# A two-layer attention and expert kernel: some of the first attention's exponentials are made on VectorE by a polynomial, its values pair each head's next ready bank, and the attention programs are written out

## The chip, the cores and the metric

The kernel runs on one core of a Trainium2 chip. The metric is the device time of one execution in microseconds (us): the median over several executions. Engines are named as in the profile: PE is TensorE (PEld its weight loads), DVE is VectorE, ACT is ScalarE, POOL is GpSimd, and SP queues most of the DMA transfers.

## The reference

The input x has 4096 rows of 256. Two layers follow each other; each is an attention and a mixture of 8 experts, and each half adds to x.

```python
x = x + attn_a(layernorm(x))      # 16 heads of 16, rope, full attention over 4096
x = x + ffn(layernorm(x))         # 8 experts, each takes its 512 best rows
x = x + attn_b(layernorm(x))      # 16 heads of 16, causal, relative bias within 128
x = x + ffn(layernorm(x))

# attn_a, per head, all in f32 (rope turns q and k):
dot = einsum('bhqd,bhkd->bhqk', q, k) / sqrt(16)
att = softmax(dot)                # 16 x 4096 x 4096 exponentials
out = einsum('bhqk,bhkd->bhqd', att, v)
```

Attention a needs 268 million exponentials; attention b, which is causal, about half of that.

## The kernel before, in words

The program is a row of stages: for each of the layers a and b it projects (`norm_project`), looks for the shift that keeps the exponentials small (`find_shift`), runs the attention (`attend`), projects its result back and normalises (`close`), chooses rows for the experts (`route`) and runs them (`run_experts`). The change is in `attend`, in the plan that it follows (`attention_plan`), and in a scale and a bound that go with the exponent's unit.

**Tiling.** `attend` takes the 16 heads in 4 groups of 4 and the queries in 8 steps of 512. Within a step it goes over 32 tiles of 128 keys. A **bank** is one head's 128 keys by 512 queries of scores, f32, and fills one PSUM bank; a step of a has 128 banks, a group 1024. Scores live in three PSUM buffers of 2, 2 and 3 banks (`TRIPS`), and one **trip** fills one of them; twelve trips are 28 banks. Some third-buffer trips are two wide, so that the count comes out; before, these "narrow" ones are the last in a group (444 trips a group in a). The eighth PSUM bank, `sums`, holds a step's result: for each head the weighted values and, in a row of its own, the sum of the weights.

**Per trip.** PE waits until ScalarE has read the buffer three trips back (`exp_done`), writes the trip's scores (L884), then adds those value tiles whose four banks, one of each head, were all ready three trips back (`add_values`, L859). The four heads go to four column groups of the array. ScalarE waits for the scores and makes one exponential per trip (L911), 1024 or 1536 columns, into one of six SBUF buffers `probs`. In b, VectorE first adds the bias to the scores of banks near the diagonal (L970, `is_near`), and ScalarE waits for that too.

**Per step.** Three trips after a step's last tile VectorE copies `sums` to one of the two halves of `out_sb` (`read_sums`, L947 to L950), which lets PE begin the next step's tiles (`out_read`); then it inverts the row sums (L954) and multiplies (L958). `read_sums` waits until the store of the step before last has left that half of `out_sb`. In b, `invert_trip` puts the reciprocal where no near bank comes within three trips; a step that finds no such place in its group is **late**: it is inverted and divided in the next group, or, for the last group, inside `close`, whose first chunks run ahead of their projection a reciprocal (L1064) and a multiply (L1066) for each late step. SP stores each divided step in four transfers.

**Order.** Nothing is scheduled by a program: each engine's list is the loop nest in the order shown. PE and VectorE have group 0 written out and groups 1 to 3 in one loop (`Fori`, L892 and L990); ScalarE's list is written out for all four groups.

Of the kernel before, what the change touches and what calls it, by code (L numbers as in the profile page):

```python
# [7 lines left out]
P = 128  # L8
HEADS = 16
HD = 16  # L10
GROUP = 4
GROUPS = HEADS // GROUP
QW = 512
# [3 lines left out]
BLOCKS = 4  # L17
MAX_DIST = 128
# [110 lines left out]
def norm_project(nc, name, K, L, source, w, qk_dram, v_dram, shift_dram, needs_shift, band, rope):  # L129
# [6 lines left out]
    with ExitStack() as ctx:  # L136
# [164 lines left out]
        def _(act):  # L301
            scale = HD ** -0.5
# [96 lines left out]
        def _(dve):  # L399
# [119 lines left out]
            link(nc.vector.tensor_scalar(most[:, 0:1], most[:, 0:1], SAFE_SCORE ** 2, None, ALU.is_gt))  # L519
# [164 lines left out]
def attention_plan(N, causal):  # L684
# [29 lines left out]
    assert sum(widths) == len(banks) and len(trips) % PROBS == 0  # L714
    return banks, trips, tiles


def attend(nc, name, L, qk_dram, v_dram, shift_dram, band, causal, w, wg_dram):
# [8 lines left out]
    banks, trips, tiles = attention_plan(N, causal)  # L727
# [6 lines left out]
    tile_trip = [max(trip_of[b] for b, _ in x[2]) for x in tiles]  # L734
    ends = [[i for i in range(TILES) if tile_trip[i] == t] for t in range(T)]

    used_by = [max(i + 1 for i, x in enumerate(tiles) if any(trip_of[b] <= t for b, _ in x[2])) for t in range(T)]
# [30 lines left out]
    quiet = [t for t in range(DEPTH, T) if not any(is_near[t + 1:t + 4])]  # L768
# [12 lines left out]
    for c in load_order:  # L781
        last = max(i for i, x in enumerate(tiles) if x[1] // KEYS == c)
        frees[tiles[last][0]].append((c, last + 1))

    first_of_step = {banks_before[s]: s for s in steps}
    first_of_chunk = {min(b for x in tiles if x[1] // KEYS == c for b, _ in x[2]): c for c in load_order}

    with ExitStack() as ctx:
# [3 lines left out]
        probs = [S.sb(f"probs{i}", [P, TRIPS[i % DEPTH] * QW]) for i in range(PROBS)]  # L792
# [56 lines left out]
        def _(pe):  # L849
            def add_values(g, t):  # L850

                for i in ends[t % T]:
                    s, k, pieces = tiles[i]
                    if i == tiles_before[s]:
                        pe.wait_ge(out_read, g * QC + (s + 1 - (QC if t < 0 else 0)))
                    for bank, (_, h, lo, w, at) in pieces:
                        trip = trip_of[bank]
                        at += (bank - trips[trip][0]) * QW
                        last = nc.tensor.matmul(  # L859
                            sums[h * 2 * HD:(h + 1) * 2 * HD, lo:lo + w],  # L860
                            values[:, k, h * 2 * HD:(h + 1) * 2 * HD],
                            probs[trip % PROBS][:, at:at + w],
# [28 lines left out]
            group(0, False)  # L891
            with pe.Fori(1, GROUPS) as g:  # L892
                group(g, True)
# [5 lines left out]
        def _(act):  # L899
            def group(g, follows):  # L900

                for t, (first, n) in enumerate(trips):
# [3 lines left out]
                    if t >= PROBS:  # L906

                        act.wait_ge(tile_done, g * TILES + used_by[t - PROBS])
                    elif follows:
                        act.wait_ge(tile_done, g * TILES + (used_by[t - PROBS] - TILES))  # L910
                    nc.scalar.activation(probs[t % PROBS][:, 0:n * QW], scores[t % DEPTH][:, 0:n * QW], ACT.Exp).then_inc(exp_done, 1)  # L911
# [18 lines left out]
        def _(dve):  # L930
# [10 lines left out]
            nc.vector.tensor_copy(scratch[:, :], inverse[:, 0, 0:1]).then_inc(out_read, 1)  # L941

# [16 lines left out]

            def group(g, follows):  # L960

                for t, (first, n) in enumerate(trips):
                    for bank in range(first, first + n):
# [3 lines left out]
                        for h, heads_, at, w, b in near(bank):  # L967
                            at += (bank - first) * QW
                            block_ = scores[t % DEPTH][:, at:at + heads_ * w].rearrange("p (h w) -> p h w", h=heads_)
                            last = nc.vector.tensor_tensor(block_, block_, band[:, bass.ds(g * GROUP + h, heads_, 2), b:b + w], ALU.add)  # L970
# [18 lines left out]
            group(0, False)  # L989
            with dve.Fori(1, GROUPS) as g:  # L990
                group(g, True)
# [702 lines left out]
```

## Time and profile before

| | us |
|---|---|
| median of 3 runs | 3939.13 (3937.03 to 3940.24) |
| the profiled execution's own time | 3950.32 |
| its span in the trace | 3948.5 |
| PE busy in it | 3516.4 (89%) |
| ACT busy in it | 3050.1 (77%) |
| DVE busy in it | 1072.4 (27%) |
| POOL busy in it | 245.9 (6%) |
| attention a, first to last exponential | 152.3 to 2032.3 |

The shares are averages over stages with different limits. Attention a is 1880 of the 3950 us and attention b some 1030; the stages between them are bound in other ways, and the change does not touch them.

### The profile page before, as it was taken

The page shows a single profiled execution, that of the slowest core. Times are in us where ns is not written, and L with a number is a line of the kernel's source. Part 1 is how long each engine was busy: PE and PEld are TensorE (multiplying, and loading weights), DVE is VectorE, ACT ScalarE, POOL GpSimd, SP SyncE. Part 2 cuts the span into 40 slices and gives each one's busy share as a digit, 9 for nine tenths or more (in the row PEclk, how much of TensorE's full clock was granted, in tenths as well). Part 3 has the DMA queues.
Part 4 walks back from the last instruction along what each step waited for, and adds up shares of the span by engine and source line. Part 5 has one row for each costly group of instructions (what it writes and reads, how often), then busy time and mean ns, then how long its engine had stood idle before and what let it go on. Part 6 is the DMA issues. An engine that isn't in the chain of part 4 may idle for free. (4 is left out here: it accounts for less than half of the span.)

```text
span 3948.5 us, 57412 instructions
## 1 busy us (share of the span) xinstructions
PE 3516.4 (89%) x22104; PEld 1271.8 (32%) x22104; DVE 1072.4 (27%) x2342; ACT 3050.1 (77%) x3020; POOL 245.9 (6%) x193
## 2 busy tenths in 40 slices
PE   7699999999999999999993896699999999997297
PEld 4222222222222222222242453323233232234154
DVE  7410111011011011011036434423324134236632
ACT  4599999999999999999960113499899998993011
POOL 0200000000000000000000341110000000000043
PEclk9799999999999999999996898799899998999599
DMA  6700012000210003000011345811212112002143
GB/s 226 203 11 11 7 25 52 7 12 12 46 26 12 7 12 65 7 12 9 2 53 37 104 102 183 234 23 32 46 29 50 25 34 61 12 15 91 40 108 67
DMA packets 138765, 208.09 MB, mean 53 GB/s; under 512 B 19184, under 2 KB 85360, under 8 KB 136304
## 3 DMA queue, kind: packets, MB, share of 16 engines
q1 hardware_dynamic: 126192, 187.40, 17.4%
q0 software_dynamic: 12288, 16.79, 2.5%
q8 instruction: 192, 3.15, 0.3%
q14 instruction: 93, 0.76, 0.1%
HBM read 118.91 MB, written 76.55 MB: 50 GB/s over the span
## 5 line engine op out<-in xcount | busy, mean ns | idle before, releaser
L911 ACT ACTIVATE a_probs<-a_scores 128x1024 f32<-128x1024 f32 (+1 forms) x1776 | 1861.9, 1478 | 19.9 <-PE a_scores L884 19.5
L859 PE MATMUL a_sums<-a_probs,a_values 128*32 128x512 f32 x8192 | 1098.5, 608 | 8.1 <-DVE a_scratch L941 3.2
L911 ACT ACTIVATE b_probs<-b_scores 128x1024 f32<-128x1024 f32 x912 | 968.9, 1292 | 64.0 <-PE b_scores L884 33.0
L884 PE MATMUL a_scores<-a_q_split,a_k_split 50*128 50x512 f32 x4096 | 869.7, 461 | 72.7 <-ACT a_probs L911 39.8
L884 PEld LDWEIGHTS a_scores<-a_q_split,a_k_split 50*128 50x128 f32 x4096 | 373.2, 185 | 1026.3 <-ACT a_probs L911 872.3
L859 PE MATMUL b_sums<-b_probs,b_values 128*32 128x512 f32 (+3 forms) x4608 | 583.3, 585 | 5.4 <-DVE b_out_sb L947 3.1
L884 PE MATMUL b_scores<-b_q_split,b_k_split 50*128 50x512 f32 (+3 forms) x2304 | 468.6, 446 | 78.3 <-ACT b_probs L911 53.5
L947 DVE COPY a_out_sb<-a_sums 128x512 f32<-128x512 f32 x32 | 22.1, 692 | 1696.0 <-PE a_sums L859 1696.0
L884 PEld LDWEIGHTS b_scores<-b_q_split,b_k_split 50*128 50x128 f32 x2304 | 212.8, 189 | 561.4 <-ACT b_probs L911 457.7
L970 DVE TENSOR_TENSOR b_scores<-b_scores,b_band 128x256 f32<-128x256 f32 (+2 forms) x560 | 181.2, 399 | 635.4 <-PE b_scores L884 632.6
L859 PEld LDWEIGHTS a_sums<-a_probs,a_values 128*32 128x32 f32 x8192 | 161.5, 108 | 346.3 <-issue 326.2
L859 PEld LDWEIGHTS b_sums<-b_probs,b_values 128*32 128x32 f32 x4608 | 96.0, 109 | 193.0 <-issue 170.3
L1518 ACT ACTIVATE a_gate<-a_p 128x512 f32<-128x512 f32 x32 | 19.1, 597 | 153.2 <-PE a_p L1471 153.2
L1518 ACT ACTIVATE b_gate<-b_p 128x512 f32<-128x512 f32 x32 | 19.1, 597 | 153.1 <-PE b_p L1471 153.1
L1471 PE MATMUL a_p<-a_xgT,a_w 128*128 128x512 f32 x256 | 115.8, 601 | 6.2 <-issue 5.4
L1471 PE MATMUL b_p<-b_xgT,b_w 128*128 128x512 f32 x256 | 115.8, 601 | 6.2 <-issue 5.4
L1220 POOL IOTA a_index<- 128x256 int32 x1 | 0.3, 349 | 1906.0 <-SPq L1158 1906.0
L954 DVE RECIPROCAL a_inverse<-a_inverse 128x512 f32<-128x512 f32 x32 | 107.3, 3353 | 1.1
L954 DVE RECIPROCAL b_inverse<-b_inverse 128x512 f32<-128x512 f32 x32 | 107.3, 3352 | 0.9
L1508 ACT COPY b_xgT<-b_p_t 128x512 f32<-128x512 f32 x16 | 9.3, 582 | 81.4 <-PE b_p_t L1462 81.4
L1508 ACT COPY a_xgT<-a_p_t 128x512 f32<-128x512 f32 x16 | 9.3, 581 | 81.2 <-PE a_p_t L1462 81.2
L1220 POOL IOTA b_index<- 128x256 int32 x1 | 0.3, 349 | 1073.0 <-SPq L1158 1073.0
(327 smaller groups left out, 2053.4 us busy)
## 6 DMA issues: line engine op xcount, KB each, us to landing
qk_parts<-a_num SPq DMA_DIRECT2D x64, 256.0 KB, 4.1
qk_parts<-b_num SPq DMA_DIRECT2D x64, 256.0 KB, 3.5
a_k_split<-qk_parts SPq DMA_DIRECT2D x96, 128.0 KB, 4.5
a_w<-in_w SPq DMA_DIRECT2D x24, 512.0 KB, 5.1
b_k_split<-qk_parts SPq DMA_DIRECT2D x96, 128.0 KB, 4.4
b_w<-in_w SPq DMA_DIRECT2D x24, 512.0 KB, 5.2
values<-a_v SPq DMA_DIRECT2D x8, 1024.0 KB, 6.0
a_values<-values SPq DMA_DIRECT2D x16, 512.0 KB, 5.9
```

The lines of the kernel that those rows point to most:

```text
L859: last = nc.tensor.matmul(sums[h * 2 * HD:(h + 1) * 2 * HD, lo:lo + w], values[:, k, h * 2 * HD:(h + 1) * 2 * HD], probs[trip % PROBS][:, ...
L884: last = nc.tensor.matmul(scores[t % DEPTH][:, at:at + w], k_split[k // KEYS][head_rows(h, ROWS), h // 2, k % KEYS * P:(k % KEYS + 1) * P] ...
L911: nc.scalar.activation(probs[t % PROBS][:, 0:n * QW], scores[t % DEPTH][:, 0:n * QW], ACT.Exp).then_inc(exp_done, 1)
L947: nc.vector.tensor_copy(out_sb[:, s % 2, :], sums[:, :]).then_inc(out_read, 1)
L954: nc.vector.reciprocal(inverse[:, s % 2, :], inverse[:, s % 2, :]).then_inc(inverted, 1)
L970: last = nc.vector.tensor_tensor(block_, block_, band[:, bass.ds(g * GROUP + h, heads_, 2), b:b + w], ALU.add)
L1220: nc.gpsimd.iota(index[:, :], [[1, W]], base=0, channel_multiplier=W).then_inc(index_ready, 1)
L1471: last = nc.tensor.matmul(out[:, n % 2, 0:CAP], w[:, b, c, m * P:(m + 1) * P], xgT[:, b, c, :], start=(c == 0), stop=(c == C2 - 1))
L1508: nc.scalar.copy(xgT[:, e % 2, c, :], p_t[:, 0:CAP]).then_inc(taken, 1)
L1518: nc.scalar.activation(gate[:, n % 2, :], p_1[:, n % 2, 0:CAP], ACT.Silu).then_inc(gate_done, 1)
```

## The change

Four things are done in `attend`, the first two of them for a alone.

1. **Aside banks.** In each step, from the seventh trip on and about every six trips, the third bank of a three-bank trip is left out of ScalarE's exponential, which then has 1024 columns instead of 1536. VectorE copies that bank from PSUM to SBUF with a lower bound (`logs`), and raises 2 to its power there: it rounds with an added constant, takes the fraction, makes the exponent's bits with a shift and an or, and multiplies out a polynomial of fifth degree; nine instructions of 128x512 f32, one from PSUM and eight within SBUF, three of them with one tensor as input and six with two (`scalar_tensor_tensor`). The instructions of one job are spread over about eleven trips and lie between those of the next. There are three sets of buffers. PE waits for the copy (`copied`) before it writes that score buffer again, and for the last instruction (`raised`) before the value matmul of that bank. The scores of a are made in units of log 2, and ScalarE's exponential multiplies back with its free scale. The plan gives 54 such banks a group, 216 in all.
2. **Value tiles.** A tile of a is no longer one key tile's four banks, but each head's next bank in the order in which they come ready; an aside bank counts as ready ten trips after its scores. The number of tiles, weights and matmuls stays. `probs` has nine buffers instead of six, and a group 441 trips instead of 444; its five narrow ones are spread.
3. **Programs written out.** The loops of PE and VectorE are gone, in a and in b.
4. **b's narrow trips and late steps.** b's narrow trips are spread over the group too. The search for a quiet place now looks past the group's end, and the places move: steps 6 and 7 are late instead of step 7 alone, and the reciprocal of step 5 comes near the end of the group.

The core of the diff:

```diff
-    cycles = 2 * -(-len(banks) // (2 * sum(TRIPS)))
+    rounds = ring // DEPTH
+    cycles = rounds * -(-len(banks) // (rounds * sum(TRIPS)))
     narrow = cycles * sum(TRIPS) - len(banks)
-    widths = [w for cycle in range(cycles) for w in (TRIPS if cycle < cycles - narrow else TRIPS[:-1] + (TRIPS[-1] - 1,))]
+    short = {(i + 1) * cycles // narrow - 1 for i in range(narrow)}
+    widths = [w for cycle in range(cycles) for w in (TRIPS[:-1] + (TRIPS[-1] - 1,) if cycle in short else TRIPS)]
...
+        t = begin + ASIDE_FROM
+        while t + ASIDE_LAG - 1 <= end:
+            if trips[t][1] == TRIPS[-1]:
+                aside[trips[t][0] + TRIPS[-1] - 1] = (t, min(t + ASIDE_LAG, end))
+                t += ASIDE_EVERY
+            else:
+                t += 1
+        streams = [sorted((aside[b][1] if b in aside else trip_of[b], b, p) for b in mine for p in banks[b][1] if p[1] == h)
+                   for h in range(GROUP)]
+        tiles += [(s, None, [x[1:] for x in together]) for together in zip(*streams)]
...
-        return next((t for t in range(ended[s] + DEPTH + 1, last) if not any(is_near[t + 1:t + 4])), last)
+        return next((t for t in range(ended[s] + DEPTH + 1, last) if not any((is_near * 2)[t + 1:t + 4])), last)
...
+                        if bank in aside:
+                            job = (g - (1 if t < 0 else 0)) * ASIDES + asides.index(bank)
+                            pe.wait_ge(raised, job + 1)
+                            source, at = powers[job % JOBS], 0
...
                         pe.wait_ge(exp_done, g * T + (t - DEPTH + 1))
+                        if t - DEPTH in aside_in:
+                            pe.wait_ge(copied, g * ASIDES + aside_in[t - DEPTH] + 1)
...
-            group(0, False)
-            with pe.Fori(1, GROUPS) as g:
-                group(g, True)
+            for g in range(GROUPS):
+                group(g, g > 0)
...
+                    if t in aside_in:
+                        n -= 1
...
+                    nc.scalar.activation(probs[t % ring][:, 0:n * QW], scores[t % DEPTH][:, 0:n * QW], ACT.Exp,
+                                         scale=1.0 if causal else 1 / LOG2E).then_inc(exp_done, 1)
...
+                if u == 0:
+                    if job >= JOBS:
+                        dve.wait_ge(raised, job - JOBS + 1)
+                    V.tensor_scalar(log[:, :], source, LOWEST_POWER, None, ALU.max).then_inc(copied, 1)
+                elif u == 1:
+                    dve.wait_ge(copied, job + 1)
+                    refine(job, u, V.tensor_scalar(turn[:, :], log[:, :], ROUNDER, None, ALU.add))
+                elif u == 2:
+                    refine(job, u, V.scalar_tensor_tensor(out=log[:, :], in0=turn[:, :], scalar=ROUNDER, in1=log[:, :],
+                                                          op0=ALU.subtract, op1=ALU.subtract))
+                elif u == 3:
+                    bits = turn[:, :].bitcast(I32)
+                    refine(job, u, V.tensor_scalar(bits, bits, 23, TOP_BITS, ALU.logical_shift_left, ALU.bitwise_or))
...
+                elif u < 8:
+                    n = 8 - u
+                    refine(job, u, V.scalar_tensor_tensor(out=power[:, :], in0=power[:, :],
+                                                          scalar=(-1) ** (5 - n) * POWER[n] / POWER[5],
+                                                          in1=log[:, :], op0=ALU.add, op1=ALU.mult))
+                else:
+                    V.scalar_tensor_tensor(out=power[:, :], in0=power[:, :], scalar=-POWER[0] / POWER[5],
+                                           in1=turn[:, :], op0=ALU.add, op1=ALU.mult).then_inc(raised, 1)
...
+                    if t in aside_in:
+                        dve.wait_ge(scores_ready, g * BANKS + (first + n))
+                        raise_powers(g * ASIDES + aside_in[t], 0, scores[t % DEPTH][:, (n - 1) * QW:n * QW])
+                    for j, u in aside_steps.get(t, []):
+                        raise_powers(g * ASIDES + j, u, None)
```

Three places in the engines' lists show it. The first is **ScalarE** in attention a, trips 0 to 8 of group 0. Before, with the buffers numbered:

```order
L911 ACTIVATE a3_probs0<-a3_scores0 128x1024
L911 ACTIVATE a3_probs1<-a3_scores1 128x1024
L911 ACTIVATE a3_probs2<-a3_scores2 128x1536
L911 ACTIVATE a3_probs3<-a3_scores0 128x1024
L911 ACTIVATE a3_probs4<-a3_scores1 128x1024
L911 ACTIVATE a3_probs5<-a3_scores2 128x1536
L911 ACTIVATE a3_probs0<-a3_scores0 128x1024
L911 ACTIVATE a3_probs1<-a3_scores1 128x1024
L911 ACTIVATE a3_probs2<-a3_scores2 128x1536
```

The same nine trips on ScalarE now:

```order
L958 ACTIVATE a3_probs0<-a3_scores0 128x1024
L958 ACTIVATE a3_probs1<-a3_scores1 128x1024
L958 ACTIVATE a3_probs2<-a3_scores2 128x1536
L958 ACTIVATE a3_probs3<-a3_scores0 128x1024
L958 ACTIVATE a3_probs4<-a3_scores1 128x1024
L958 ACTIVATE a3_probs5<-a3_scores2 128x1536
L958 ACTIVATE a3_probs6<-a3_scores0 128x1024
L958 ACTIVATE a3_probs7<-a3_scores1 128x1024
L958 ACTIVATE a3_probs8<-a3_scores2 128x1024
```

The ninth trip has lost its third bank; every second three-bank trip does, until the step nears its end. Over all of a, 1776 exponentials (1232 narrow, 544 wide) become 1764 (1412 narrow, 352 wide).

The second place is **VectorE** in the middle of a step of a. Before, its list for a holds only the five instructions of each step's end:

```order
L947 COPY a_out_sb<-a_sums 128x512
L949 COPY a_scratch<-a_out_sb 128x1
L950 STREAM_SHUFFLE a_inverse<-a_out_sb 128x512
L954 RECIPROCAL a_inverse<-a_inverse 128x512
L958 TENSOR_TENSOR a_out_sb<-a_out_sb,a_inverse 128x512
```

Now there are jobs between them; here the end of one job (buffers 0), most of the next (buffers 1) and the beginning of a third:

```order
L1026 TENSOR_SCALAR a3_logs1<-a3_scores2 128x512
L1044 SCALAR_TENSOR_TENSOR a3_powers0<-a3_powers0,a3_logs0 128x512
L1029 TENSOR_SCALAR a3_turns1<-a3_logs1 128x512
L1044 SCALAR_TENSOR_TENSOR a3_powers0<-a3_powers0,a3_logs0 128x512
L1031 SCALAR_TENSOR_TENSOR a3_logs1<-a3_turns1,a3_logs1 128x512
L1044 SCALAR_TENSOR_TENSOR a3_powers0<-a3_powers0,a3_logs0 128x512
L1035 TENSOR_SCALAR a3_turns1<-a3_turns1 128x512
L1048 SCALAR_TENSOR_TENSOR a3_powers0<-a3_powers0,a3_turns0 128x512
L1040 SCALAR_TENSOR_TENSOR a3_powers1<-a3_logs1 128x512
L1026 TENSOR_SCALAR a3_logs2<-a3_scores2 128x512
```

From one copy (L1026) to the next stand nine instructions, alternately of two jobs. The copy of a job waits for its scores, so a job that is not through by then delays it.

The third place is **VectorE** at the end of a group of b. Before, the last near banks, then the reciprocal of the step that was just read, and the loop's branch:

```order
L947 COPY b_out_sb<-b3_sums 128x512
L949 COPY b3_scratch<-b_out_sb 128x1
L950 STREAM_SHUFFLE b_inverse<-b_out_sb 128x512
L970 TENSOR_TENSOR b3_scores1<-b3_scores1,b_band 128x256
L970 TENSOR_TENSOR b3_scores1<-b3_scores1,b_band 128x128
L970 TENSOR_TENSOR b3_scores1<-b3_scores1,b_band 128x256
L970 TENSOR_TENSOR b3_scores1<-b3_scores1,b_band 128x128
L970 TENSOR_TENSOR b3_scores2<-b3_scores2,b_band 128x512 x2
L954 RECIPROCAL b_inverse<-b_inverse 128x512
L958 TENSOR_TENSOR b_out_sb<-b_out_sb,b_inverse 128x512
L990 UNCONDITIONAL_BRANCH
```

Now the list runs on into the next group:

```order
L1066 TENSOR_TENSOR b3_scores2<-b3_scores2,b_band 128x512 x2
L1003 RECIPROCAL b_inverse<-b_inverse 128x512
L1007 TENSOR_TENSOR b_out_sb<-b_out_sb,b_inverse 128x512
L1066 TENSOR_TENSOR b3_scores0<-b3_scores0,b_band 128x256 x2
L1066 TENSOR_TENSOR b3_scores1<-b3_scores1,b_band 128x256 x2
L996 COPY b_out_sb<-b3_sums 128x512
L998 COPY b3_scratch<-b_out_sb 128x1
L999 STREAM_SHUFFLE b_inverse<-b_out_sb 128x512
L1003 RECIPROCAL b_inverse<-b_inverse 128x512
L1007 TENSOR_TENSOR b_out_sb<-b_out_sb,b_inverse 128x512
L1003 RECIPROCAL b_inverse<-b_inverse 128x512
L1007 TENSOR_TENSOR b_out_sb<-b_out_sb,b_inverse 128x512
```

The reciprocal at the group's end is now that of step 5, and those of steps 6 and 7 stand behind the first near banks of the next group. The copy of step 7 (L996) uses the half of `out_sb` that step 5's store has to leave first.

## Rows read from the trace of the kernel before

**Rows 1.** The page's costliest groups: line, count, busy us, mean ns, idle before.
```profile
L911 ACT ACTIVATE a_probs<-a_scores 128x1024 f32<-128x1024 f32 (+1 forms) x1776 | 1861.9, 1478 | 19.9 <-PE a_scores L884 19.5
L911 ACT ACTIVATE b_probs<-b_scores 128x1024 f32<-128x1024 f32 x912 | 968.9, 1292 | 64.0 <-PE b_scores L884 33.0
```

**Rows 2.** Windows: us; busy of PE, PEld, DVE, ACT, POOL; PEclk.
```profile
612.00:634.00 22.00, 21.35 (x145) 6.30 (x143) 5.55 (x6) 22.00 (x24) 0.00 (x0) 1.00 0.65 112
...
1080.00:1102.00 22.00, 18.97 (x111) 5.47 (x103) 4.53 (x5) 17.40 (x18) 0.00 (x0) 0.84 0.42 72
```

**Rows 3.** Windows: the middle of a's second group, same columns.
```profile
700.00:1000.00 300.00, 291.97 (x1984) 85.45 (x1981) 27.77 (x30) 299.94 (x284) 0.00 (x0) 1.00 0.04 10
```

**Rows 4.** Groups by line on ScalarE, 594.2 to 624.9 us: narrow trips only.
```profile
L911 ACT ACTIVATE a_probs<-a_scores 128x1024 f32<-128x1024 f32 x35 | 32.5, 1521 | 0.0
```

**Rows 5.** Timeline of PE from 720 us: start, us, instructions.
```profile
721.80 0.49 PE L884 MATMUL a_scores<-a_q_split,a_k_split 50*128 50x512 f32 x2
722.22 1.07 PE L859 MATMUL a_sums<-a_probs,a_values 128*32 128x512 f32 x8
723.22 0.96 PE L884 MATMUL a_scores<-a_q_split,a_k_split 50*128 50x512 f32 x5
724.11 1.07 PE L859 MATMUL a_sums<-a_probs,a_values 128*32 128x512 f32 x8
```

**Rows 6.** Waits of ScalarE at two group edges of a, 1080:1110 and 1550:1580.
```profile
ACT a_probs L911 <- PE a_scores L884: 4.5, 3, 2.0
...
ACT a_probs L911 <- PE a_scores L884: 6.5, 4, 2.4
```

**Rows 7.** Line 892, PE's loop: duration ns min, median, max.
```profile
L892 PEldq COMPARE_BRANCH  x6: 79/3441/3885, 1087.4 to 3572.9; - x6
```

**Rows 8.** Groups by line and shape on VectorE: count, busy us, mean ns.
```profile
L970 DVE TENSOR_TENSOR b_scores<-b_scores,b_band 128x512 f32<-128x512 f32 x64 | 41.3, 692 | 0.0
...
L958 DVE TENSOR_TENSOR a_out_sb<-a_out_sb,a_inverse 128x512 f32<-128x512 f32 x32 | 22.1, 692 | 1.1
...
L467 DVE TENSOR_TENSOR a_prod<-a_qk,a_sin 128x1024 f32<-128x1024 f32 x16 | 18.8, 1209 | 0.0
...
L505 DVE TENSOR_SCALAR b_band<-b_band,b_far 128x256 f32<-128x256 f32 x16 | 4.3, 349 | 0.0
```

**Rows 9.** Timeline of VectorE: a step's end in a.
```profile
626.72 0.69 DVE L947 COPY a_out_sb<-a_sums 128x512 f32<-128x512 f32 x1 [52.50 <-PE a_sums L859]
627.45 0.15 DVE L949 COPY a_scratch<-a_out_sb 128x1 f32<-128x1 f32 x1
...
631.69 0.69 DVE L958 TENSOR_TENSOR a_out_sb<-a_out_sb,a_inverse 128x512 f32<-128x512 f32 x1
```

**Rows 10.** Timeline of VectorE at two group edges of b.
```profile
2800.64 0.69 DVE L958 TENSOR_TENSOR b_out_sb<-b_out_sb,b_inverse 128x512 f32<-128x512 f32 x1
...
2802.57 0.68 DVE L947 COPY b_out_sb<-b_sums 128x512 f32<-128x512 f32 x1
...
3062.01 1.43 DVE L970 TENSOR_TENSOR b_scores<-b_scores,b_band 128x256 f32<-128x256 f32 x4 [2.61 <-issue]
```

**Rows 11.** Timeline of ScalarE at the same two edges.
```profile
2802.09 5.12 ACT L911 ACTIVATE b_probs<-b_scores 128x1024 f32<-128x1024 f32 x5 [3.63 <-DVE b_scores L970]
...
3062.85 5.12 ACT L911 ACTIVATE b_probs<-b_scores 128x1024 f32<-128x1024 f32 x5 [6.33 <-DVE b_scores L970]
```

**Rows 12.** Stores of divided steps of b: us from issue to landing.
```profile
DMA to landing us min/median/max: 1.9/2.5/5.2
```

**Rows 13.** Timeline of VectorE in b's close.
```profile
3583.36 3.35 DVE L1064 RECIPROCAL b_inverse<-b_inverse 128x512 f32<-128x512 f32 x1
3586.75 0.69 DVE L1066 TENSOR_TENSOR b_out_sb<-b_out_sb,b_inverse 128x512 f32<-128x512 f32 x1
...
3602.30 1.22 DVE L1068 TENSOR_TENSOR b_X<-b_X,b_py 128x1024 f32<-128x1024 f32 x1 [1.34 <-PE b_py L1117]
```

More of the change, by code:

```diff
@@ L301, in _ @@
         def _(act):
-            scale = HD ** -0.5
+            scale = HD ** -0.5 * (LOG2E if rope else 1.0)
             def root(c):
@@ L709, in attention_plan @@
             tiles.append((s, k, [(b, p) for b in range(first, len(banks)) for p in banks[b][1] if p[0] == k]))
[L710 removed]
+    rounds = ring // DEPTH
+    cycles = rounds * -(-len(banks) // (rounds * sum(TRIPS)))
     narrow = cycles * sum(TRIPS) - len(banks)
[L712 removed]
+    short = {(i + 1) * cycles // narrow - 1 for i in range(narrow)}
+    widths = [w for cycle in range(cycles) for w in (TRIPS[:-1] + (TRIPS[-1] - 1,) if cycle in short else TRIPS)]
     trips = [(sum(widths[:t]), w) for t, w in enumerate(widths)]
[L714 to L715 removed]
+    assert sum(widths) == len(banks) and len(trips) % ring == 0
+    if causal:
+        return banks, trips, tiles, {}
+    trip_of = [t for t, (_, n) in enumerate(trips) for _ in range(n)]
+    aside, tiles = {}, []
+    for s in range(QC):
+        mine = [b for b, x in enumerate(banks) if x[0] == s]
+        begin, end = trip_of[mine[0]], trip_of[mine[-1]]
+        t = begin + ASIDE_FROM
[8 more added lines that the diff above has]
+        tiles += [(s, None, [x[1:] for x in together]) for together in zip(*streams)]
+    return banks, trips, tiles, aside
 def attend(nc, name, L, qk_dram, v_dram, shift_dram, band, causal, w, wg_dram):
@@ L726, in attend @@
     VW = GROUP * 2 * HD
-    banks, trips, tiles = attention_plan(N, causal)
+    ring = PROBS if causal else PROBS + DEPTH
+    banks, trips, tiles, aside = attention_plan(N, causal, ring)
+    asides = sorted(aside)
+    ASIDES = len(asides)
+    aside_in = {aside[b][0]: j for j, b in enumerate(asides)}
     BANKS, T, TILES = len(banks), len(trips), len(tiles)
@@ L733, in attend @@
     trip_of = [t for t, (_, n) in enumerate(trips) for _ in range(n)]
-    tile_trip = [max(trip_of[b] for b, _ in x[2]) for x in tiles]
+    tile_trip = [max(aside[b][1] if b in aside else trip_of[b] for b, _ in x[2]) for x in tiles]
+    assert tile_trip == sorted(tile_trip)
     ends = [[i for i in range(TILES) if tile_trip[i] == t] for t in range(T)]
-    used_by = [max(i + 1 for i, x in enumerate(tiles) if any(trip_of[b] <= t for b, _ in x[2])) for t in range(T)]
+    used_by = [max(i + 1 for i, x in enumerate(tiles) if any(trip_of[b] <= t and b not in aside for b, _ in x[2])) for t in range(T)]
+    aside_used = [next(i + 1 for i, x in enumerate(tiles) if any(y == b for y, _ in x[2])) for b in asides]
+    aside_steps = {}
+    for j, b in enumerate(asides):
+        for u in range(1, 9):
+            aside_steps.setdefault(min(aside[b][0] + 1 + 3 * (u - 1) // 2, T - 1), []).append((j, u))
     def near(bank):
@@ L987, in group @@
                             divide(g, s, i + 1)
-            group(0, False)
-            with dve.Fori(1, GROUPS) as g:
-                group(g, True)
+            for g in range(GROUPS):
+                group(g, g > 0)
             for s in steps:
```

55 lines of the change are left out of this document (41 added, 14 removed).

## The prediction

> **What bounds the kernel now.** I read the page's costliest groups first, then stretches of attention a, then single rows. ScalarE's exponentials of a are the largest group: 1861.9 us busy in a stage of 1880 us, with 19.9 us idle [rows 1]. In the middle of a group ScalarE is busy for 299.94 of 300 us and PE for 291.97, at full granted clock [rows 3]. So ScalarE sets a's pace, PE is close behind it, and VectorE, with 27.77 us, is nearly free. That is what the change wants to use: work can leave ScalarE, but only as far as PE allows, and VectorE must deliver in time. Of the idle 19.9 us, 11.0 are at two of the three group edges [rows 6], where PE's loop branches: its compare-and-branch takes 3441 ns in the median [rows 7], and the granted clock is 0.84 around it, while at the edge without a branch it stays 1.00 and ScalarE never stops [rows 2]. In b ScalarE waits 64.0 us on 968.9 [rows 1]; the group edges there are a place that the change touches.
>
> **ScalarE's part.** Thirty-five narrow trips in a row took 32.5 us with 1.521 us for one [rows 4], so they start (32.5 - 1.52) / 34 = 0.911 us apart. In the regular stretch 284 trips took 299.94 us [rows 3], 3.168 us for two narrow trips and a wide one, so a wide one costs 3.168 - 1.822 = 1.346 us, and a cycle of 12 trips and 28 banks 12.67 us. The lists show 180 narrow trips more and 192 wide ones fewer: 180 x 0.911 - 192 x 1.346 = 164.0 - 258.4 = **-94.4 us**. A step of a then costs ScalarE 55.0 us (353 x 0.911 + 88 x 1.346 = 440.0 a group, by 8) instead of 58.1.
>
> **PE's part.** The matmuls are the same in number, so PE's floor stays and comes into reach. I read it in two ways. Starts that follow each other without a wait [rows 5]: a value tile 1.00 us (722.22 to 723.22), two banks of scores 0.42, five 0.89; so 0.157 for each further bank, and 0.73 for four. A cycle of 28 banks has seven value tiles between runs of 5, 4, 5, 5, 2, 5 and 2 banks: 7.00 + 4 x 0.89 + 0.73 + 2 x 0.42 = 12.13 us, or 55.45 us for a step of 128 banks. The other way is the busy share: 291.97 / 299.94 x 12.67 = 12.33 us, 56.4 us a step, which counts the modelled ends of matmuls that overlap. Both lie above ScalarE's 55.0. PE is ahead by at most three buffers, so it can't save up over a whole step, and waits of the two engines for each other add something to the lower reading; I take the middle, 55.9 us. That gives back 0.9 x 32 steps = **+29 us** (bounds 14 and 45).
>
> The pairing of values only changes which buffers a tile's four matmuls read; tiles, matmuls and weight loads are equal in number, and I cost it at nothing, as long as PE finds the last of the four ready. Two waits are added in PE's list, and behind each stands all that PE has to do, with ScalarE waiting for scores. `copied`: the copy (some 0.7 us) starts with the scores, while ScalarE's exponential of the same trip lasts longer than that, so it costs nothing unless VectorE is late. `raised`: a job's last instruction is listed 11 trips after its copy and its matmul comes 13 trips after, so VectorE may be about 2.0 us late. Where a step's first copy is listed behind the reciprocal of the step before, up to 0.8 us may be lost, in 8 of 32 steps: 6 us at most, inside the bounds above.
>
> **VectorE's part.** Six trips last 55.9 / 55.1 x 6 = 6.08 us, and in them nine instructions must pass. The nearest rows [rows 8] are the 128x512 f32 additions, 692 ns each and 64 of them in 41.3 us (0.645 apart), and the multiply of two f32 tiles in SBUF, 692 ns as well: a second operand in SBUF costs nothing there. For the copy and the six with two tensors I take 0.645; for the two others, from SBUF with one tensor, 0.5 (349 ns for half the size, 0.69 as an upper end). A job is 7 x 0.645 + 2 x 0.5 = 5.5 us and fits into 6.08. The upper end is nine times the spacing of dependent instructions, 626.72 to 627.45 [rows 9], 0.73 each: 6.57 us. The step's end, 5.66 us [rows 9], lies in the ten or so trips without jobs. So VectorE's own time is hidden, with a tenth to spare; it is the term with the thinnest cover.
>
> **Loops and lists.** Written out, PE has no branch at the edges, and ScalarE's wait there goes: **-11.0 us**. Next late there is nothing: the edge of group 0, which has no branch, shows the state without it [rows 2]. That longer lists cost fetching is bounded at nothing by ScalarE's list, which is written out already and runs without a gap in rows 3. By the Trainium skill (Advanced Engine Details and Errata, Control Flow Timing) a compare-and-branch takes about 108 ns; by that figure the two edges would be worth 0.2 us and the forecast 11 us higher; the row's 3441 ns speaks against it.
>
> **Attention b.** Its loop edges go too: ScalarE idles 6.33 us at an edge with a branch and 3.63 at the one without [rows 11], and VectorE 2.61 in the branch itself [rows 10]: 2 x -2.7 = -5.4. Against it stands the moved reciprocal. Step 7's copy now waits until step 5's store has left the buffer, and that store waits for step 5's multiply, which used to be step 6's at this place: 2801.33 for its end [rows 10], some 1.8 for issuing four transfers and 2.5 to land [rows 12], 2805.6 instead of 2802.57, so 3.1 us later. PE needs that copy for the next group's first tile, three trips after its scores: 0 to 3.1 reach ScalarE, I take 1.5, at three edges +4.5. At the end the same delay holds up the close, +3.1, and one more reciprocal and multiply stand in it, 3.35 + 0.69 = 4.04 us [rows 13], of which the 1.34 us wait two chunks on can hide part: 2.7 to 4.0, I take 3.4. b in all: -5.4 + 4.5 + 3.1 + 3.4 = **+5.6 us** (-3 to +11).
>
> **The sum.** -94.4 - 11.0 + 29 + 5.6 = -70.8 us on the profiled execution's 3950.3: 3879.5. That execution is 0.28% above the median of 3939.13; scaled by 0.9972 the forecast is **3868 us**.
>
> **Rivals.** *ScalarE still sets the pace.* Both readings of PE contain waits that would shrink, and its true floor is below 55.0: then the +29 goes, and the time is 3850.5, scaled 3840. For it speaks that PE always found the time at 3.168 us per three trips; against it, that both readings exceed 55.0. *VectorE paces the jobs.* At 6.57 us a job it falls behind by 0.49 in each of the 6.75 jobs a step, 3.3 us, of which 2.0 are covered: 1.3 x 32 = 42 us more, 3921, scaled 3910. For it: each instruction carries a wait for an earlier one. Against it: two jobs are interleaved, so the one just ahead is of the other job.
>
> *Slower: the six instructions with three operands stream at half rate.* No row shows that form at this size. An f32 instruction of twice the columns takes 1209 ns [rows 8], so one at half rate would start some 0.52 later, about 1.165 us apart, and a job would take 0.65 + 1.0 + 7.0 = 8.6 us against 6.08: 6.75 x 2.56 - 2.0 = 15.3 us a step, 489 in all, 4368, scaled 4356. It decides from 70.8 / 32 = 2.2 us a step: (2.2 + 2.0) / 6.75 + 6.08 = 6.71 us a job, that is 0.84 us for each of the six. Against it speaks that the two-tensor multiply, which reads both of its f32 tiles from SBUF, has the same 692 ns as the addition that reads one from PSUM [rows 8]. The Trainium skill (Vector Engine (DVE) Microarchitecture Reference, Points that are easy to get wrong) says just this of the scalar-tensor-tensor form: with two sources in SBUF that are not bf16 it halves its throughput. By that rule the change would lose; the trace has no row of it.
>
> *The change does less than it says.* The plan gives 216 aside banks, not 224; that is in the counts already. The eight missing would be worth 8 x 0.435 = 3.5 us.
>
> **Chances.** The forecast, PE between its two readings: 0.50. ScalarE setting the pace, 3840: 0.15. VectorE pacing, 3910: 0.14; still later, but faster than before: 0.05. No change within 0.2% (about what a measurement of this kernel can tell from none), a mix of VectorE's lateness: 0.04. Half rate or another price of the new form above 0.84 us: 0.12. So faster 0.84, same 0.04, slower 0.12. The range reaches from ScalarE's pace with b's better end (3832) to VectorE's pace (3915) and leaves out some 0.2.
>
> **What would show it.** In the profile after: ScalarE's 1764 exponentials near 1767 us busy (1861.9 - 94.4), with its idle time in a about 29 us and nearly all for scores of PE; PE's busy share in a step at 0.98 or more. No branch rows at the edges, granted clock 1.00 there. VectorE's new instructions near 0.65 us apart, jobs under 6.08 us. If ScalarE's idle time is small, the first rival holds; if PE waits for VectorE, the second; if the six instructions show over 0.84 us, the third. b's close should begin some 3 us later after its last exponential. What would make the forecast wrong altogether is a VectorE late by more than its two trips, since every trip then waits for it.

## The result and the profile after

The changed kernel takes 3907.27 us (median of 4 runs, 3900.97 to 3910.94), before 3939.68 on the same chip: a ratio of 0.9914, with a 95% interval of 0.9897 to 0.9930. It is faster, by 32 us and not by the 71 that were forecast. The profiled execution took 3903.95 us, 46.4 less than that of before. Stage times come from these two executions and so show 14 us more than the medians do: that of before lies 11 us above its median, this one 3 below.

From first to last exponential, attention a went from 1880.0 us to 1836.3 (-43.7; forecast -76.4), and b from 1032.9 to 1024.5. What follows b's last exponential went from 371.7 us to 378.0.

The page's groups, against [rows 1]:

```profile
L958 ACT ACTIVATE a_probs<-a_scores 128x1024 f32<-128x1024 f32 (+1 forms) x1764 | 1785.1, 1167 | 53.0 <-PE a_scores L930 51.5
```

By line and shape, VectorE's new instructions, against [rows 8]:

```profile
L1044 DVE SCALAR_TENSOR_TENSOR a_powers<-a_powers,a_logs 128x512 f32<-128x512 f32 x648 | 450.6, 695 | 4.1
...
L1026 DVE TENSOR_SCALAR a_logs<-a_scores 128x512 f32<-128x512 f32 x216 | 148.3, 687 | 247.8 <-PE a_scores L930 247.8
...
L1029 DVE TENSOR_SCALAR a_turns<-a_logs 128x512 f32<-128x512 f32 x216 | 93.2, 431 | 0.8
```

ScalarE has the 1764 exponentials of the plan. They keep it busy for 76.8 us less, where 94.4 were forecast, and it now waits 51.5 us for PE where it was 19.5. The two go together. Where there is no wait, starts are 0.91 us apart behind a narrow exponential and 1.34 behind a wide one in the mean, as priced; but the last narrow one before a wait takes 1.11 us in the mean, since no other overlaps its end, and there are some 120 such stops. The new VectorE form has its price: 695 ns a piece, like the multiply of [rows 8]; nothing runs at half rate. By the Trainium skill (Vector Engine (DVE) Microarchitecture Reference, Points that are easy to get wrong) it should: the trace contradicts that for f32 in SBUF.

The same stretch as [rows 3], by windows:

```profile
700.00:1000.00 300.00, 296.23 (x2032) 89.51 (x2035) 210.22 (x355) 294.71 (x293) 0.00 (x0) 1.00 0.04 10
```

PE is now the busier of the two, ScalarE has gaps, and 293 trips pass where it was 284, so one step takes 300 / 293 x 441 / 8 = 56.4 us. The forecast had 55.9; this is the upper of its two readings of PE. That is one part of what is missing. The other is in the first step. ScalarE's waits from 200 to 300 us and PE's from 150 to 200 (who waited for whom: us, times, longest):

```profile
ACT a_probs L958 <- PE a_scores L930: 18.6, 8, 13.7
...
PE a_sums L903 <- DVE a_powers L1048: 11.3, 1, 11.3
```

One wait of 13.7 us, and behind it PE waiting for a polynomial. VectorE's timeline there:

```profile
177.81 0.69 DVE L1026 TENSOR_SCALAR a_logs<-a_scores 128x512 f32<-128x512 f32 x1 [0.54 <-PE a_scores L930]
178.41 2.90 DVE L1044 SCALAR_TENSOR_TENSOR a_powers<-a_powers,a_logs 128x512 f32<-128x512 f32 x1
181.23 2.60 DVE L1029 TENSOR_SCALAR a_turns<-a_logs 128x512 f32<-128x512 f32 x1
183.75 2.86 DVE L1044 SCALAR_TENSOR_TENSOR a_powers<-a_powers,a_logs 128x512 f32<-128x512 f32 x1
...
197.26 2.83 DVE L1040 SCALAR_TENSOR_TENSOR a_powers<-a_logs 128x512 f32<-128x512 f32 x1
200.02 0.68 DVE L1026 TENSOR_SCALAR a_logs<-a_scores 128x512 f32<-128x512 f32 x1
```

And GpSimd's, in the change and then before:

```profile
178.38 21.16 POOL L973 TENSOR_TENSOR a_X<-a_X,a_bias 128x1024 f32<-128x1024 f32 x8 [24.88 <-DMA a_wg<-in_wg]
```
```profile
179.36 19.59 POOL L925 TENSOR_TENSOR a_X<-a_X,a_bias 128x1024 f32<-128x1024 f32 x8 [24.65 <-DMA a_wg<-in_wg]
```

GpSimd adds the output bias to X, eight additions of 2.6 us. In that stretch VectorE gets through exactly eight instructions, and each takes as long as one addition and a little more. Before, the same additions ran beside a VectorE that had nothing to do from 162 to 220 us.

PE's wait is 11.3 us and the stall costs more, as the experiments show. Part of the rest is PE's clock, by windows:

```profile
188.00:208.00 20.00, 9.81 (x34) 2.70 (x34) 16.97 (x14) 4.41 (x4) 11.23 (x5) 0.50 0.00 0
```

The granted clock is 0.50, the lower of TensorE's two levels (1.2 of 2.4 GHz), for some 10 us after PE has work again: two value tiles take 1.93 us where it is otherwise 1.06. In the same stretch without the additions (e1 below) it is 1.00.

At the end of b, against [rows 13], VectorE's timeline shows the two costs that were forecast:

```profile
3530.88 0.69 DVE L996 COPY b_out_sb<-b_sums 128x512 f32<-128x512 f32 x1 [3.80 <-DMA b_num<-b_out_sb]
...
3533.44 3.35 DVE L1159 RECIPROCAL b_inverse<-b_inverse 128x512 f32<-128x512 f32 x1
...
3544.80 3.35 DVE L1159 RECIPROCAL b_inverse<-b_inverse 128x512 f32<-128x512 f32 x1
```

Step 7's copy waits 3.80 us for step 5's store, the close begins 9.2 us after the last exponential instead of 6.5, and a second reciprocal stands in it.

### The profile page after: what moved, and what is told of

It is laid out like the page before. It is cut to its first block and busy times, and to the rows that moved or that the text cites. A ratio compares the mean times of both kernels' runs of the same rounds, so it can differ in the third digit from the quotient of the medians.

```text
span 3902.2 us, 57439 instructions
## 1 busy us (share of the span) xinstructions
PE 3479.9 (89%) x22104; PEld 1277.1 (33%) x22104; DVE 2189.5 (56%) x4288; ACT 2973.3 (76%) x3008; POOL 247.5 (6%) x193
## 5 line engine op out<-in xcount | busy, mean ns | idle before, releaser
L958 ACT ACTIVATE a_probs<-a_scores 128x1024 f32<-128x1024 f32 (+1 forms) x1764 | 1785.1, 1167 | 53.0 <-PE a_scores L930 51.5
L930 PE MATMUL a_scores<-a_q_split,a_k_split 50*128 50x512 f32 x4096 | 848.7, 457 | 37.1 <-DMA a_q_split<-shift 25.3
L930 PEld LDWEIGHTS a_scores<-a_q_split,a_k_split 50*128 50x128 f32 x4096 | 381.9, 185 | 962.6 <-ACT a_probs L958 786.5
L903 PE MATMUL b_sums<-b_probs,b_values 128*32 128x512 f32 (+3 forms) x4608 | 573.7, 575 | 16.7 <-DVE b_out_sb L996 15.5
L1044 DVE SCALAR_TENSOR_TENSOR a_powers<-a_powers,a_logs 128x512 f32<-128x512 f32 x648 | 450.6, 695 | 4.1
L1026 DVE TENSOR_SCALAR a_logs<-a_scores 128x512 f32<-128x512 f32 x216 | 148.3, 687 | 247.8 <-PE a_scores L930 247.8
L903 PE MATMUL a_sums<-a_powers,a_values 128*32 128x512 f32 x432 | 226.7, 607 | 11.3 <-DVE a_powers L1048 11.3
L996 DVE COPY a_out_sb<-a_sums 128x512 f32<-128x512 f32 x32 | 22.1, 692 | 283.7 <-PE a_sums L903 283.7
L903 PEld LDWEIGHTS b_sums<-b_probs,b_values 128*32 128x32 f32 x4608 | 94.4, 108 | 196.2 <-issue 160.6
L1040 DVE SCALAR_TENSOR_TENSOR a_powers<-a_logs 128x512 f32<-128x512 f32 x216 | 150.3, 696 | 1.5
L1048 DVE SCALAR_TENSOR_TENSOR a_powers<-a_powers,a_turns 128x512 f32<-128x512 f32 x216 | 150.3, 696 | 1.1
L1031 DVE SCALAR_TENSOR_TENSOR a_logs<-a_turns,a_logs 128x512 f32<-128x512 f32 x216 | 150.3, 696 | 0.8
```

Of the source, the lines that this page charges most:

```text
L903: last = nc.tensor.matmul(sums[h * 2 * HD:(h + 1) * 2 * HD, lo:lo + w], values[:, k, h * 2 * HD:(h + 1) * 2 * HD], source[:, at:at + w], s ...
L930: last = nc.tensor.matmul(scores[t % DEPTH][:, at:at + w], k_split[k // KEYS][head_rows(h, ROWS), h // 2, k % KEYS * P:(k % KEYS + 1) * P] ...
L958: nc.scalar.activation(probs[t % ring][:, 0:n * QW], scores[t % DEPTH][:, 0:n * QW], ACT.Exp, scale=1.0 if causal else 1 / LOG2E).then_inc ...
L1026: V.tensor_scalar(log[:, :], source, LOWEST_POWER, None, ALU.max).then_inc(copied, 1)
L1031: refine(job, u, V.scalar_tensor_tensor(out=log[:, :], in0=turn[:, :], scalar=ROUNDER, in1=log[:, :], op0=ALU.subtract, op1=ALU.subtract))
L1040: refine(job, u, V.scalar_tensor_tensor(out=power[:, :], in0=log[:, :], scalar=-POWER[4] / POWER[5], in1=log[:, :], op0=ALU.add, op1=ALU.m ...
```

## The experiments

Times of a and b are from the first to the last exponential of the profiled execution, the tail what follows; the ratio is to the kernel before on the same chip. A row without a ratio is a single execution.

| | a | b | tail | median or one run | ratio (95%) |
|---|---|---|---|---|---|
| before | 1880.0 | 1032.9 | 371.7 | 3939.68 | |
| changed | 1836.3 | 1024.5 | 378.0 | 3907.27 | 0.9914 (0.9897 to 0.9930) |
| e1 no GpSimd additions | 1818.6 | 1028.2 | 377.5 | 3891.50 | 0.9867 (0.9850 to 0.9885) |
| e2 before, loops written out | 1868.3 | 1028.3 | 369.8 | 3933.11 | 0.9968 (0.9953 to 0.9983) |
| e3 no aside banks | 1867.6 | 1030.8 | 377.7 | 3939.07 | 0.9992 (0.9981 to 1.0002) |
| e4 every nine trips | 1871.5 | 1030.4 | 377.9 | 3947.13 | 1.0017 (1.0006 to 1.0028) |
| e5 lighter PE | 1835.5 | 1036.9 | 377.7 | 3914.47 | |
| e6 two of nine | 1818.1 | 1024.5 | 377.6 | 3883.55 | |
| e7 additions by step | 1819.9 | 1024.3 | 377.5 | 3891.01 | 0.9867 (0.9844 to 0.9890) |
| e8 late rule undone | 1834.5 | 1035.2 | 373.5 | 3910.95 | 0.9918 (0.9895 to 0.9941) |
| e9 from 5, due 12 | 1830.9 | 1030.4 | 377.5 | 3903.95 | 0.9903 (0.9888 to 0.9918) |
| e10 heavier PE | 1877.9 | 1024.5 | 378.0 | 3946.85 | |
| e11 heavier PE, no asides | 1888.9 | 1030.6 | 377.7 | 3961.64 | |
| e12 due 12 | 1809.9 | 1031.0 | 377.4 | 3881.57 | 0.9842 (0.9829 to 0.9856) |

**The stall at the beginning.** Without the additions of a:

```diff
-                nc.gpsimd.tensor_tensor(X[:, c * R:(c + 1) * R, :], X[:, c * R:(c + 1) * R, :], bias[:, :, :].to_broadcast([P, R, 256]),
-                                        ALU.add).then_inc(based, 1)
+                if causal:
...
+                    nc.gpsimd.tensor_tensor(X[:, c * R:(c + 1) * R, :], X[:, c * R:(c + 1) * R, :], bias[:, :, :].to_broadcast([P, R, 256]),
+                                            ALU.add).then_inc(based, 1)
```

> The changed kernel with GpSimd's eight additions of the output bias to X left out in attention a (so a's bias is missing in the result). In the profile of the changed kernel these additions run from 178.4 to 199.5 us, and the eight VectorE instructions on SBUF in just that stretch take 2.56 to 2.90 us each instead of 0.42 to 0.69; PE then waits 11.3 us for a polynomial and ScalarE 13.7. Theory: the two engines hinder each other in SBUF, so without the additions these VectorE instructions take their usual 0.42 to 0.69 us, the long wait is gone, and attention a (1836.3 us from first to last exponential) is about 17 us shorter, 1819; one execution near 3887 against 3904. Rival: VectorE is slow there for another reason (the loads of the stage's beginning, cold start); then the eight instructions stay at 2.5 us and more, and the time at 3904.

a came out 17.8 us shorter, as the theory had it. The additions are the cause.

The other way round, with VectorE's part cut (the `return` leaves out instructions two to eight):

```diff
+                if 0 < u < 8:
+                    return
...
-                    V.scalar_tensor_tensor(out=power[:, :], in0=power[:, :], scalar=-POWER[0] / POWER[5],
-                                           in1=turn[:, :], op0=ALU.add, op1=ALU.mult).then_inc(raised, 1)
...
+                    V.scalar_tensor_tensor(out=power[:, :], in0=log[:, :], scalar=-POWER[0] / POWER[5],
+                                           in1=log[:, :], op0=ALU.add, op1=ALU.mult).then_inc(raised, 1)
```

> The changed kernel with seven of the nine VectorE instructions of a job left out (the copy from PSUM stays, and one instruction of three operands that ends the job; the weights of the aside banks are wrong numbers). Theory: outside the first 50 us VectorE's work is hidden, so only the stall at the beginning goes: a near 1819 as without GpSimd's additions. Rival: VectorE's chain costs time in every step (a port that it shares, or late results): then a is 20 us or more below 1819.

1818.1: with the additions in place the stall goes, and nothing else does. Seven ninths of VectorE's work cost the steady steps nothing; its time is hidden there, as forecast.

And a version that computes everything:

```diff
             for c in range(QC):
+                if not causal:
+                    pool.wait_ge(divided, LATE + c + 1)
```

> The changed kernel, all of it computed, with GpSimd's eight additions of a put apart: each waits until VectorE has divided one more step of group 0, so that it falls into the trips without aside banks. Theory: an addition of 2.6 us then meets at most the first instructions of one job, whose lateness the two trips of slack cover; a as in the kernel without these additions, 1819 to 1823, and one execution near 3888. Rival: each addition still delays a job, and eight small stalls of about 2 us stand in for the one of 17: a 1832 or more.

1819.9, 16.4 less than the changed kernel. GpSimd's timeline has one addition a step now; the first of the eight:

```profile
224.89 2.38 POOL L975 TENSOR_TENSOR a_X<-a_X,a_bias 128x1024 f32<-128x1024 f32 x1 [69.91 <-DVE a_out_sb L1009]
```

**The loops, and what is left without aside banks.** The kernel before, on PE (and the same on VectorE):

```diff
-            group(0, False)
-            with pe.Fori(1, GROUPS) as g:
-                group(g, True)
+            for g in range(GROUPS):
+                group(g, g > 0)
```

> The kernel before with only the loops of PE and VectorE written out, nothing else. Theory of the prediction: the two branch edges of a are worth 11.0 us (a 1880.0 to 1869) and the two of b 5.4 us (b 1032.9 to 1027.5): 16 us, a ratio near 0.996, granted clock 1.00 at the edges of a. Rival: longer lists cost fetching, or the edge's pause is there without a branch; then a stays at 1880 and the ratio at 1.000.

-11.8 us in a, where -11.0 was forecast; ScalarE is busy for all 30 us of the edge of groups 1 and 2, and the clock stays up (by windows, against [rows 2]):

```profile
1070.00:1100.00 30.00, 29.45 (x195) 8.60 (x197) 5.55 (x6) 30.00 (x33) 0.00 (x0) 1.00 0.50 95
```

The changed kernel with no aside bank:

```diff
-        t = begin + ASIDE_FROM
+        t = end
```

> The changed kernel without a single aside bank: ScalarE makes all exponentials, with the paired value tiles, nine probs buffers, written-out lists and b's new places. ScalarE's 441 trips a group (299 narrow, 142 wide) cost 299 x 0.911 + 142 x 1.346 = 463.5 us, as before. Theory: pairing and the ring cost and bring nothing here, so a is as in the kernel before without branches, about 1869 us, and one execution about 3937 (3904 + 33). Rival: pairing slows PE; then a is longer than that, and the part of the forecast that was missed lies there.

1867.6: pairing the value tiles and the nine `probs` buffers cost nothing by themselves. The whole is 6 us slower than the kernel with the loops alone, and the tail is 7.9 longer: that is b's new late step. The aside banks are thus worth 1867.6 - 1836.3 = 31 us with the stall, and 49 without it (e1).

**What sets the pace with aside banks.** Fewer of them:

```diff
-ASIDE_FROM, ASIDE_EVERY, ASIDE_LAG = 6, 6, 10
+ASIDE_FROM, ASIDE_EVERY, ASIDE_LAG = 6, 9, 10
```

> The changed kernel with an aside bank every nine trips at the earliest, 39 a group instead of 54. ScalarE's own work in a grows by 60 x 0.435 = 26 us. Theory: in the stretches with aside banks PE sets the pace (12.07 us for 28 banks there, its floor was read as 12.13), and between them ScalarE does; at nine trips 21 banks cost ScalarE 9.07 us and PE 9.10, so nearly nothing is lost: a within 1836 to 1846 us. Rival: ScalarE's work sets the time and a constant loss is added; then a is 26 us longer, 1862.

Both expectations fell: 1871.5, 3.9 us more than with no aside bank at all. The difference lies in the stall at the beginning, which this run has too and the one without aside banks has not: ScalarE waits 18.3 us for PE from 150 to 300 us, there 8.6. But the steady steps gained next to nothing either: from 700 to 1000 us 286 trips pass, as many as without aside banks, where the change has 293. ScalarE's own work is as planned, and in that stretch it and PE both have gaps (busy 293.6 and 291.9 of 300 us). ScalarE waits less often than in the change (81 times for 112), but longer: leaving out the longest wait of each, 0.55 us in the mean for 0.34. Its row for 150 to 2040 us:

```profile
ACT a_probs L958 <- PE a_scores L930: 49.2, 81, 5.5
```

PE's timeline shows such a place, value tiles with only two banks of scores ahead of one of them:

```profile
719.05 0.50 PE L930 MATMUL a_scores<-a_q_split,a_k_split 50*128 50x512 f32 x2
719.48 1.06 PE L903 MATMUL a_sums<-a_probs,a_values 128*32 128x512 f32 x8
```

Just then ScalarE has no scores, by its timeline:

```profile
721.04 29.84 ACT L958 ACTIVATE a_probs<-a_scores 128x1024 f32<-128x1024 f32 x29 [0.41 <-PE a_scores L930]
```

Nine trips are 21 banks, so that the aside bank goes round all four heads; when the round is over, a tile is caught up. At six trips only two heads alternate. That this is why nine trips gain nothing in the steady steps is read from the two plans and was not tried by itself.

A lighter PE (16 of 512 columns in every eighth value tile):

```diff
+                        if not causal and i % 8 == 4:
+                            w = 16
```

> The changed kernel with the value matmuls of every eighth tile of a cut to 16 of 512 columns (so those keys are missing in the sums of most queries); waits, buffers and order stay. It takes about 4 x 0.7 = 2.8 us a step from PE and nothing from ScalarE or VectorE. Theory: ScalarE's 1.41 us of waits a step (45 us in all, beside the stall at the beginning) come from PE's throughput, a quarter microsecond every 12 trips in the stretches with aside banks and half a microsecond where two value tiles come close together. With PE lighter most of it goes: a 30 to 42 us shorter than 1836.3, that is 1794 to 1806. Rival: the waits are VectorE's lateness (copied, raised, the reading of the sums), which PE's load doesn't touch: then a stays within 6 us of 1836.

a stayed at 1835.5, by the numbers the rival. But the rival laid the waits to VectorE's lateness, and cutting VectorE's work (e6) brought the steady steps nothing; and the granted clock fell in several stretches (0.96 from 300 to 400 us, 0.97 from 400 to 500 and from 700 to 1000), which the change doesn't show there. Where it stayed at 1.00 the theory holds; 500 to 700 us, lighter PE first, the changed kernel behind it:

```profile
500.00:700.00 200.00, 195.95 (x1382) 61.48 (x1381) 139.26 (x232) 199.73 (x199) 0.00 (x0) 1.00 0.19 38
```
```profile
500.00:700.00 200.00, 198.84 (x1360) 59.69 (x1357) 136.54 (x227) 197.63 (x196) 0.00 (x0) 1.00 0.19 38
```

ScalarE is nearly full again, with 199 trips for 196. As a test of a's total this run is inconclusive: why the clock fell, and what it cost, is not shown. So the opposite, a heavier PE, with and without aside banks:

```diff
-                    for bank, (k, h, lo, w, at) in pieces:
+                    for bank, (k, h, lo, w, at) in pieces + (pieces if not causal and i % 16 == 4 else []):
```

> The changed kernel with two of the 32 value tiles of each step of a run twice (so their keys count twice in the sums): 2.0 us a step more for PE, 64 us in all, nothing more for ScalarE or VectorE, and no fall of the clock as when PE is made lighter. Theory: with aside banks PE has no time left (floor 55.45 us a step, ScalarE 55.2), so most of it shows: a 1836 + 45 to 64, 1881 to 1900. Rival: PE still has slack and the waits come from elsewhere: a under 1846.

> The control: the same two value tiles run twice in the changed kernel without aside banks, where ScalarE needs 57.9 us a step and a was 1867.6. Theory: PE's slack of 2.5 us a step hides nearly all of it, a up to 1885. Rival (PE binds with and without aside banks): a 1867.6 + 64, 1930.

Of 64 us more for PE, 41.6 show with aside banks and 21.3 without: both a little off what was expected, the first below and the second above, but twice as much where ScalarE has less to do. So PE's reserve is mostly used up, and yet it is not the one bound; that an added tile also hurts where it falls, since PE can be ahead by three buffers at most, is argued from the plan.

**b's late step.** The search as before, in `invert_trip` and in `quiet`:

```diff
-        return next((t for t in range(ended[s] + DEPTH + 1, last) if not any((is_near * 2)[t + 1:t + 4])), last)
+        return next((t for t in range(ended[s] + DEPTH + 1, last) if not any(is_near[t + 1:t + 4])), last)
```

> The changed kernel with b's search for a quiet place as before (it does not look past the group's end), so that step 7 alone is late. Theory: the end of b, from the last exponential to the end of the kernel, goes back from 378 us to about 371 (the delay of step 7's copy and one reciprocal and multiply less), and the three group edges gain up to 4.5 us: one execution 7 to 11 us shorter than 3904. Rival: the moved reciprocal earns at the edges what it costs in the close; then the time stays within 3 us.

The tail got 4.5 us shorter, b 10.7 longer, and the whole no faster (0.9918 to 0.9914): the rival, and a little worse than it by the profiled executions (+3.8 us, where it had 3). ScalarE's wait at the first group edge of b tells why, and the other two edges show the same 3.62 and 7.61 us; the changed kernel, then with the rule undone:

```profile
2754.53 5.12 ACT L958 ACTIVATE b_probs<-b_scores 128x1024 f32<-128x1024 f32 x5 [3.62 <-DVE b_scores L1066]
```
```profile
2759.78 5.12 ACT L958 ACTIVATE b_probs<-b_scores 128x1024 f32<-128x1024 f32 x5 [7.61 <-DVE b_scores L1066]
```

**A better version.** The additions by step, and other places for the aside banks. First:

```diff
-ASIDE_FROM, ASIDE_EVERY, ASIDE_LAG = 6, 6, 10
+ASIDE_FROM, ASIDE_EVERY, ASIDE_LAG = 5, 6, 12
```

> GpSimd's additions apart by step as before, all computed, and the aside banks from the sixth trip of a step on and due 12 trips after their scores instead of 10 (54 a group). Value tiles bunch at the step's edge where an aside bank's tile is caught up, half a microsecond of ScalarE's time each; the moved plan has fewer of these. Theory: about 0.4 us a step less than the kernel with the additions apart (a 1819.9), a 1806 to 1812, one execution near 3880. Rival: the first copy of a step now stands behind the reciprocal of the step before, PE waits for it, and a is 1820 or more.

The rival: 1830.9, with PE waiting 18.8 us for copies, most of it (some 16 us) where the copy stands behind a reciprocal in VectorE's timeline (PE's waits, 150 to 2000 us):

```profile
PE a_scores L930 <- DVE a_logs L1028: 18.8, 19, 2.0
```

Then:

```diff
-ASIDE_FROM, ASIDE_EVERY, ASIDE_LAG = 6, 6, 10
+ASIDE_FROM, ASIDE_EVERY, ASIDE_LAG = 6, 6, 12
```

> As the one before but from the seventh trip on, as in the change (51 aside banks a group). ScalarE has 12 x 0.43 = 5 us more to do than in the kernel with the additions apart, and 0.2 to 0.3 us a step fewer waits. Theory: a 1813 to 1819. Rival: fewer aside banks cost what they cost ScalarE and the later due time brings nothing: a 1825.

1809.9, better than expected, and 3881.57 us in all, a ratio of 0.9842 (0.9829 to 0.9856): faster than both kernels, with 51 aside banks a group instead of 54. Against the additions by step alone (0.9844 to 0.9890) the intervals of the whole still touch; it is a that shows the later due time, 10.0 us shorter. ScalarE's waits for PE from 150 to 2000 us are down to 20.2:

```profile
ACT a_probs L958 <- PE a_scores L930: 20.2, 44, 4.1
```

## Why the prediction was right in part and wrong in size

The direction was right and the time lay in the range; the gain was 32 us by the medians, and 46 by the profiles on which the sum was made, where 71 were forecast. By these, a gained 33 us less than forecast and b with its tail 8 more.

- **ScalarE's part, -94.4.** Held as a price: the trips and the spacing of their starts are as worked out, and e3 puts all of the gain beyond the loops on the aside banks. The sign that was named for it did not show: 1785.1 us busy where 1767 was expected and 53.0 idle for 29, since each stop also costs overlap.
- **Loops, -11.0.** Held: -11.8 (e2). The 108 ns of the Trainium skill (Advanced Engine Details and Errata, Control Flow Timing) would have made it 0.2.
- **"So VectorE's own time is hidden".** This step failed, in the first step of a only: 17.8 us (e1), of which PE's wait for a late polynomial is 11.3. The forecast priced VectorE's instructions from rows where GpSimd did nothing. The row of GpSimd's additions was in the trace of before, at 179.4 us, and the prediction did not read it. In the steady steps it held (e6): the instructions cost 0.69 and 0.43 us and a job fits into six trips.
- **PE's part, +29 (14 to 45).** Mis-sized: 1818.6 - 1880.0 = -61.4 without the stall, so the term is -61.4 + 94.4 + 11.0 = 44, almost the upper bound. That is what the other terms leave over, but the steady steps give the same by themselves: (56.4 - 55.0) x 32 = 45. The middle was chosen on the ground that waits add "something". What makes them so large is shown in part: a heavier PE shows twice as much with aside banks as without (e10, e11), so its reserve is mostly gone; but moving due times alone took 10 us out of a with PE's work unchanged (e12), so the 44 is not set by PE's work alone. That ScalarE and PE are so even that each uneven place in the order costs one of them fits both, and is argued.
- **b, +5.6.** The tail was right (+6.3 for 6.5: 2.7 for the store, the rest for the second reciprocal). The edges were wrong: -5.4 for the branches held (e2: -4.6 in b, and 3.63 us of wait at all three edges), but the moved reciprocal cost them nothing, and undoing it lengthened the wait at each of the three by 4 us (e8). b's own time moves by some 12 us between kernels with the same b (1024.3 to 1036.9), so that its sum of -2 is not known to better than that.
- **The rivals.** Half rate: false, 695 ns. VectorE pacing: false in the steady state. ScalarE alone setting the pace: false, it waits.

The two failed terms, 17.8 and 15, are the 33 us that a gained less than forecast.

## What to carry to other kernels

Before work goes to an engine that is nearly free, look at what works in the same memory beside it, and when: an engine that was harmless beside an idle neighbour is part of the critical path once the neighbour works. And when one engine is relieved until the next is even with it, the sum of work alone no longer gives the time, as the waits come on top; here a later due time brought more than three further aside banks a group (e12 against e7).

## What the runs showed of the hardware

While GpSimd added two f32 tiles in SBUF (2.4 to 2.8 us each), VectorE's instructions with two tensors in SBUF took 2.8 to 2.9 us instead of 0.69, and those with one, which otherwise run at 431 ns, 2.56 to 2.60: one VectorE instruction for each addition. The additions themselves took 21.16 us in a row instead of 19.59. The Trainium skill (SBUF — State Buffer, Who interferes with whom) states this: VectorE with two SBUF inputs, or in a two-port mode, and a GpSimd instruction that reads SBUF shut each other out for a whole instruction. The trace agrees, eight against eight. A VectorE copy from PSUM was not slowed: in e6, where it ran beside the same additions, each of four took 0.69 us.

The branches at the end of PE's and VectorE's long loop bodies, taken out together in e2, cost a some 6 us an edge (11.8 over two), with the granted clock at 0.84 around it [rows 2]; written out, it stayed at 1.00. And a PE that was made lighter (e5, one execution) had a lower granted clock in several stretches, 0.96 to 0.97 where the change has 1.00, and a got no shorter; that the clock took the gain is not shown.
